# Graph attention: the softmax chain over two turns, sums 24 and additions 32 chunks behind the scores, and a ring of six groups of gathered rows

### What does this kernel compute?

```python
def gat_conv(x, src, dst, W, a_src, a_dst, b, n_nodes):
    h = x @ W
    alpha_src = h @ a_src
    alpha_dst = h @ a_dst
    e = jax.nn.leaky_relu(alpha_src[src] + alpha_dst[dst], NEG_SLOPE)
    m = jax.ops.segment_max(e, dst, num_segments=n_nodes)
    ex = jnp.exp(e - m[dst])
    s = jax.ops.segment_sum(ex, dst, num_segments=n_nodes)
    alpha = ex / (s[dst] + EPS)
    out = jax.ops.segment_sum(alpha[:, None] * h[src], dst, num_segments=n_nodes)
    return out + b
```

### Which lines change?

In a GAT stage, the weights of a group are now taken from PSUM at the start of the next turn instead of at the end of the same one; the sums follow the scores by 24 chunks instead of 16, and the additions by 32 instead of 20. The gathered rows lie in a ring of six groups instead of three, with a helper class that counts the landings. The edge weights and chunk scales get a PSUM tensor of their own in these stages. ScalarE takes the exponential ahead of the fourth quad of a turn rather than behind the third, and its quads are shifted: with 24 chunks between scores and sums, turn g holds quads 4g - 5 to 4g - 2 instead of 4g - 4 to 4g - 1. The other edge stages use the new helper with rings of three.

```diff
+RING = 6
...
+            self.by_edge_ps, self.by_edge_at = (psum(ctx, "by_edge_ps", [P, G + R]), 0) if heads == 1 else (self.small, 2 * G)
...
-            rows = [sbuf(ctx, f"rows{n}", [P, G, ROW1]) for n in range(SLOTS)]
+            gathers = Gathers([sbuf(ctx, f"rows{n}", [P, G, ROW1]) for n in range(RING)])
...
-            AFTER = {1: "score", 3: "last", 5: "running", 7: "shift", 11: "scales", 14: "weights"}
+            SUMS_BEHIND, ADDS_BEHIND = G + 2 * QUAD, 2 * G
...
+                    for g in range(NG + 2):
+                        slot = g % SLOTS
+                        scores, scaled = g < NG, 1 <= g <= NG
+                        picks = 1 <= g < NG - 1
...
+                            c = g * G + k - ADDS_BEHIND
...
+                            if inside(c):
+                                add(c, at[k % QUAD])
+                            if scaled and k == 1:
+                                weights(g - 1)
+                            if scores and k == 1:
+                                score(g)
+                            if scores and k == 4:
+                                sm.dve_last(dve, chain, g, slot)
+                            if scores and k == 7:
+                                sm.dve_running(dve, chain, g, slot)
+                            if scores and k == 10:
+                                sm.dve_shift(dve, chain, g, slot)
+                            if scores and k == 14:
+                                sm.dve_scales(dve, g)
...
-                            if sums:
-                                one_hot(g - 1, (slot - 1) % SLOTS, j)
-                            if scores and j == 2:
+                            if j == 3 and g < NG:
                                 sm.act_exp(act, g)
...
+                            quad = g * QUADS + j + 1 - SUMS_BEHIND // QUAD
+                            if inside(quad * QUAD):
+                                one_hot(quad)
...
+                            c = g * G + k - SUMS_BEHIND
+                            if inside(c):
+                                quad, n = divmod(c, QUAD)
+                                if n == 0:
+                                    pe.wait_ge(hot_ready, quad + 1)
+
+                                    wait(pe, added, (quad - QUADS + 1) * QUAD)
...
+                            if scores and k == 2:
+                                sm.pe_turn(pe, g)
+                            if scores and k == 5:
+                                sm.pe_by_head(pe, g)
+                            if scores and k == 8:
+                                sm.pe_by_row(pe, g, g % SLOTS)
+                            if scores and k == 15:
+                                sm.pe_by_edge(pe, g)
```

More of the change, by code:

```diff
@@ L1144, in pe_by_edge @@
             pe.wait_ge(self.exps_ready, g + 1)
-            nc.tensor.transpose(self.small[:, 3 * G:3 * G + R], self.exps[:, 0:P], ident[0:R, 0:R])
+            nc.tensor.transpose(self.edge_weights(), self.exps[:, 0:P], ident[0:R, 0:R])
             pe.wait_ge(self.begun, 1)
             pe.wait_ge(self.scales_ready, g + 1)
-            nc.tensor.matmul(self.small[:, 2 * G:3 * G], self.pick_feature, self.scales[:], start=True, stop=True).then_inc(self.by_edge, 1)
+            nc.tensor.matmul(self.chunk_scales(), self.pick_feature, self.scales[:], start=True, stop=True).then_inc(self.by_edge, 1)
         def act_exp(self, act, g):
@@ L1154, in edge_weights @@
         def edge_weights(self):
-            return self.small[:, 3 * G:3 * G + self.rows]
+            return self.by_edge_ps[:, self.by_edge_at + G:self.by_edge_at + G + self.rows]
         def chunk_scales(self):
[L1158 to L1179, removed]
+            return self.by_edge_ps[:, self.by_edge_at:self.by_edge_at + G]
@@ new lines, in build, with __init__, of, landed @@
+    rows_in = [[nc.alloc_semaphore(f"rows_in{n}_{j}") for j in range(QUADS)] for n in range(RING)]
+    fills = [0] * RING
+    class Gathers:
+        def __init__(self, rows):
+            self.rows, self.before = rows, list(fills)
+            for slot in range(len(rows)):
+                fills[slot] += len(range(slot, NG, len(rows)))
+        def of(self, g):
+            return self.rows[g % len(self.rows)]
+        def landed(self, eng, g, j):
+            slot = g % len(self.rows)
+            eng.wait_ge(rows_in[slot][j], (self.before[slot] + g // len(self.rows) + 1) * (16 * QUAD))
+        def run(self, pool, used, per_group, table):
+            for g in range(NG):
+                slot = g % len(self.rows)
+                for k in range(G):
+                    if k % QUAD == 0:
+                        wait(pool, used, (g - len(self.rows)) * per_group + (k // QUAD + 1) * per_group // QUADS)
+                    pool.indirect_dma_start(out=self.rows[slot][:, k, :], out_offset=None, in_=table[:, :],
+                                            in_offset=bass.IndirectOffsetOnAxis(ap=src_idx[:, g * G + k:g * G + k + 1], axis=0)
+                                            ).then_inc(rows_in[slot][k // QUAD], 16)
@@ L1191, in edges_gat @@
         with Phase() as ctx:
-            passes[0] += 1
             begun = sem(ctx, "begun")
             sm = Softmax(ctx, 1, begun)
-            rows = [sbuf(ctx, f"rows{n}", [P, G, ROW1]) for n in range(SLOTS)]
+            gathers = Gathers([sbuf(ctx, f"rows{n}", [P, G, ROW1]) for n in range(RING)])
             local = sbuf(ctx, "local", [P, NCH])
@@ L1210, in edges_gat @@
             distance, hot_ready, summed, added = (sem(ctx, n) for n in ("distance", "hot_ready", "summed", "added"))
-            AFTER = {1: "score", 3: "last", 5: "running", 7: "shift", 11: "scales", 14: "weights"}
+            SUMS_BEHIND, ADDS_BEHIND = G + 2 * QUAD, 2 * G
+            inside = lambda c: 0 <= c < NCH
             with nc.Block() as block:
@@ L1234, in _ @@
                 def _(pool):
-                    pool_gathers(pool, summed, QUADS, table1, rows)
+                    gathers.run(pool, summed, QUADS, table1)
                 @block.vector
@@ L1266, in pick_first, with add, score, weights @@
                                 dve.wait_ge(first, done[0])
-                    def add(g, slot, k, at):
+                    def add(c, at):
+                        g, k = divmod(c, G)
                         if k % QUAD == 0:
-                            dve.wait_ge(summed, g * QUADS + (k // QUAD + 1))
-                        wait(dve, added, g * G + k)
+                            dve.wait_ge(summed, c // QUAD + 1)
+                        wait(dve, added, c)
                         win = acc[0:ROW1, 0, ds(at, P)]
-                        nc.vector.scalar_tensor_tensor(win, win, sm.rescale[slot][0:ROW1, k:k + 1], window[0:ROW1, k // QUAD, k % QUAD, :],
+                        nc.vector.scalar_tensor_tensor(win, win, sm.rescale[g % SLOTS][0:ROW1, k:k + 1], window[0:ROW1, k // QUAD, k % QUAD, :],
                                                        ALU.mult, ALU.add).then_inc(added, 1)
-                    def body(g, slot, scores=True, sums=True):
-                        behind = (slot + 1) % SLOTS
+                    def score(g):
+                        for j in range(QUADS):
+                            gathers.landed(dve, g, j)
+                        chain.link(nc.vector.tensor_tensor(raw_score[:], gathers.of(g)[:, :, HID], dst_score[g % SLOTS][:], ALU.add))
+                        nc.vector.scalar_tensor_tensor(sm.score[:], raw_score[:], SLOPE, raw_score[:], ALU.mult, ALU.max).then_inc(sm.score_ready, 1)
+                    def weights(g):
+                        slot, twice = g % SLOTS, copies[:, ds(g * G, G)]
+                        dve.wait_ge(sm.by_edge, g + 1)
+                        nc.vector.tensor_tensor(weight[slot][:], sm.edge_weights(), twice, ALU.mult)
+                        nc.vector.scalar_tensor_tensor(minus[slot][:], sm.edge_weights(), -1.0, twice, ALU.mult, ALU.mult)
+                        nc.vector.tensor_copy(sm.rescale[slot][:], sm.chunk_scales()).then_inc(sm.weights_ready, 1)
+                    pick_first(0, 0)
+                    pick_first(G, 1)
+                    for g in range(NG + 2):
+                        slot = g % SLOTS
+                        scores, scaled = g < NG, 1 <= g <= NG
+                        picks = 1 <= g < NG - 1
                         if scores:
@@ L1282, in body @@
                         for k in range(G):
[L1283 to L1287, removed]
-                                if k % 4 == 0:
-                                    ahead = load_bases(base, g * G + (k + G), 4, DVE_ONLY)
-                                pick(g * G + (k + G), k, behind, ahead[k % 4])
@@ L1291, in body @@
[L1291 to L1322, removed]
+                            c = g * G + k - ADDS_BEHIND
+                            if inside(c) and k % QUAD == 0:
+                                at = load_bases(base, c, QUAD, DVE_ONLY)
@@ new lines, in _ @@
```

(79 more changed lines are left out.)

### Where does the old version spend its time?

One profiled execution on the slowest core, in us unless ns is written; L12 is line 12 of the kernel. 1 busy time (PEld: TensorE's weight loads), 2 busy tenths in 40 slices (PEclk: granted clock), 3 DMA queues, 4 the chain that ended last, 5 costly groups with the idle time before them and its releaser, 6 DMA issues. The chain is left out here.

```text
span 11729.7 us, 157598 instructions
## 1 busy us (share of the span) xinstructions
PE 7571.2 (65%) x37268; PEld 5683.9 (48%) x37268; DVE 7155.8 (61%) x26085; ACT 4310.2 (37%) x11172; POOL 8314.1 (71%) x8474
## 2 busy tenths in 40 slices
PE   5444444544444446777777788888888866666666
PEld 3333333433333336777777765666666642222224
DVE  5556565655556566777777776555555564444444
ACT  3555555545555554555555554111111120000000
POOL 3777777577777774777777734777777757777775
PEclk6555555555555557999999998778877877777676
DMA  3111111111111115555555533333333331111112
GB/s 74 32 32 32 32 32 32 30 41 32 31 32 32 32 32 154 163 159 158 158 159 158 160 100 103 103 103 106 103 103 103 95 116 52 52 52 52 52 53 80
DMA packets 757322, 945.18 MB, mean 81 GB/s; under 512 B 257569, under 2 KB 541041, under 8 KB 742950
## 3 DMA queue, kind: packets, MB, share of 16 engines
q0 software_dynamic: 292864, 549.20, 18.2%
q1 hardware_dynamic: 463542, 385.89, 10.8%
HBM read 854.68 MB, written 94.97 MB: 81 GB/s over the span
## 5 line engine op out<-in xcount | busy, mean ns | idle before, releaser
L1177 POOL DMA_INDIRECT rows<-table,src_idx x3328 | 3199.9, 962 | 1265.2 <-issue 1158.1
L1177 POOL DMA_INDIRECT rows<-kv_rows,src_idx x1664 | 1663.0, 999 | 510.7 <-issue 509.2
L1177 POOL DMA_INDIRECT rows<-zs_rows,src_idx x1664 | 1627.2, 978 | 518.6 <-issue 510.1
L1177 POOL DMA_INDIRECT rows<-h_rows,src_idx x1664 | 1624.9, 977 | 519.3 <-issue 483.1
L1366 PE MATMUL window<-hot,rows 128*66 128x128 f32 x6656 | 1648.4, 420 | 359.8 <-ACT hot L1340 359.2
L1366 PEld LDWEIGHTS window<-hot,rows 128*66 128x66 f32 x6656 | 1275.8, 223 | 467.9 <-ACT hot L1340 439.8
L1340 ACT ACTIVATE hot<-hot,weight,minus 128x128 f32<-128x128 f32 x3328 | 1369.7, 481 | 215.5 <-DVE rescale L1314 194.6
L1253 DVE SCALAR_TENSOR_TENSOR picked<-consts,local,acc 128x128 f32<-128x128 f32 x3328 | 1142.2, 343 | 359.6 <-issue 341.6
L2418 PEld LDWEIGHTS window<-hot,rows 128*128 128x128 f32 x3328 | 567.3, 257 | 1467.9 <-DMA rows<-h_rows,src_idx 1425.0
L2418 PE MATMUL window<-hot,rows 128*128 128x128 f32 x3328 | 672.3, 364 | 856.6 <-DMA rows<-h_rows,src_idx 821.0
L2385 DVE TENSOR_TENSOR acc<-acc,window 128x128 f32 x1664 | 479.9, 288 | 1127.0 <-PE count L2419 1122.4
(11 more groups left out here) (230 smaller groups left out, 14953.5 us busy)
## 6 DMA issues: line engine op xcount, KB each, us to landing
q_win<-q_rows SPq DMA_DIRECT2D x1664, 64.0 KB
start<-start_row SPq DMA_DIRECT2D x104, 1024.0 KB
rows<-table,src_idx POOLq DMA_INDIRECT x3328
rows<-kv_rows,src_idx POOLq DMA_INDIRECT x1664
rows<-zs_rows,src_idx POOLq DMA_INDIRECT x1664
rows<-h_rows,src_idx POOLq DMA_INDIRECT x1664
x<-xn SPq DMA_DIRECT2D x75, 224.0 KB
x<-x SPq DMA_DIRECT2D x75, 224.0 KB
```

What stands on the lines that cost most here:

```text
L1177: pool.indirect_dma_start(out=rows[slot][:, k, :], out_offset=None, in_=table[:, :], in_offset=bass.IndirectOffsetOnAxis(ap=src_idx[:, g * ...
```

### What were the times without the change?

| what | us |
|---|---|
| median of three runs (11727.0 to 11740.15) | 11733.07 |
| the profiled execution, its own time | 11731.65 |
| its span in the trace | 11729.7 |
| GpSimd busy | 8314.1 (71%) |
| VectorE busy | 7155.8 (61%) |
| TensorE busy | 7571.2 (65%) |
| ScalarE busy | 4310.2 (37%) |

### Did it help?

Change in run time: +0.85%.

The changed kernel took 11832.57 us (median of 7 runs, 11819.87 to 11841.36) against 11733.05 us of the kernel before (8 runs): a ratio of 1.0085, 95% interval 1.0073 to 1.0096, or about 100 us more.

What follows compares the result with a forecast made beforehand. The prediction took GpSimd's gathers to bound the GAT stages, unchanged at 208 groups of 20.2 us; 11733 us plus 6 us of drain gave about 11739 us. It predicted 11738 us, range 11718 to 11760.

Steps and rivals of the forecast that it cites:

- GpSimd sets the pace and waits for no buffer: Both GAT stages: GpSimd idles 1027.2 us before gathers, all issue, about 0.3 us each, with no buffer wait.
- the change makes no gather cheaper, so that 208 groups at 20.2 us stay as they are: GAT stages: gathers of 1.263 us, 16 a group, neither cheaper nor fewer, so no gain on the path.
- VectorE, with 6.2 us of slack a group, would only reach its wait for the rows sooner: GAT stages: shorter stalls on VectorE only bring forward its wait for gathered rows, about 6.2 us a group.
- the drain at a stage's end grows by 2.9 us: End of each GAT stage: six quads instead of five follow the last exponential, about +2.9 us each, +6 us in all.
- The way to end slower that the prediction named: GAT stages: a queue waits late each turn, overrunning VectorE's slack by 0.3 us a group; 9% for slower by over 0.2%.

### Why was the prediction wrong?

The main cause of the 100 us: gathers, GpSimd's indirect DMAs of 128 rows, wait for picks, the VectorE operations that look up the destinations' scores, and the new order let more of a pick fall into a gather's start. A pick compares an iota (the numbers 0 to 127) in SBUF and reads scores from the accumulator tensor, in SBUF too. Where such a pick runs 0.12 us after a gather's start, the gather mostly takes longer by the rest of the pick. Between 1200 and 2200 us, 175 of 773 gathers of the changed kernel met a pick so and took 0.169 us longer; before, 147 of 791 did and took 0.051 us longer. The scan that makes the shifts, which also reads two SBUF tensors, did the same to 32 gathers by 0.166 us, where before it cost 44 gathers 0.023 us.

It is shown by taking one SBUF operand away. With the iota copied to PSUM once a stage, the changed kernel took 11670.12 us and the kernel before 11665.4 us, so that the two differ by 4.7 us instead of 100, and a gather 944 and 945 ns instead of 993 and 962. About 14 us of either gain are not the picks': with the edit, one gather at each stage's start no longer took the 8.3 or 8.6 us that it had taken in both kernels.

Why it recurs group after group: VectorE begins the work of a group when the last rows land, which is at a median 0.05 us (0.07 us after the change) behind the start of a gather of a later group. From there its picks run at nearly fixed distances (medians of 0.34, 0.88, 2.73, 3.27, 4.02 us before; 0.35, 0.89, 1.99, 3.11, 3.65 us after) and the gathers 1.25 us apart. In that stretch all 47 groups of the changed kernel have a gather of over 0.99 us, and 33 of 49 before. A group took 20.19 us before and 20.70 us after, and 0.51 x 208 is 106 us.

The Trainium skill, SBUF — State Buffer, section "SBUF: two separate sides", describes such a wait: a port pair that VectorE and GpSimd share under an exclusive lock, which a VectorE operation with two SBUF inputs takes against a GpSimd operation that reads SBUF. The traces agree that a gather waits to the pick's end (0.169 us of waiting where 0.174 us of the pick was left, in the changed kernel) and that with one input in PSUM it doesn't (197 meetings, no delay). They don't bear out, for a gather, that the pair is held for the whole instruction: 53 picks that began 0.12 to 0.16 us into a gather's 0.94 us delayed nothing, and neither were they delayed.

Point by point:

- That GpSimd sets the pace and waits for no buffer: right. It issued back to back before and after, and with a ring of four instead of six the changed kernel took 11838.23 us against 11832.57 us, so the larger ring did neither harm nor good.
- That the change makes no gather cheaper, so that 208 groups at 20.2 us stay as they are: this step failed. No gather became cheaper, but each became dearer on average, 993 ns instead of 962, and a group took 20.70 us. The step took the duration of a gather as given by GpSimd alone, and it is 0.94 us only when VectorE leaves it in peace. The mean of 962 ns in the kernel before already lay 18 ns over the undisturbed gather (4.5 ns of them by two gathers of 8.3 and 8.6 us, and 17 ns gone with the iota in PSUM), a sign that was there to read: the shortest and the median gather took 940 and 944 ns.
- That VectorE, with 6.2 us of slack a group, would only reach its wait for the rows sooner: its wait did grow, to about 7.0 us a group, but that its order of work therefore costs nothing was wrong by the same fault. One memset of 485 ns a group in the kernel before, well inside the slack, made it 80 us slower, because the later picks moved against the gathers: VectorE still waited 1266.0 us for rows, but a gather took 983 ns instead of 962.
- That the drain at a stage's end grows by 2.9 us, one more quad behind the last exponential: right in kind and small. Six quads followed it instead of five. From the last group's scores to ScalarE's table load of the next stage, the second GAT stage took 24.27 us before (4469.09 to 4493.36) and 28.41 us after (4576.11 to 4604.52), so 4.1 us: 2.85 us for the quad, and the rest because the exponential itself came 1.3 us later behind the scores.
- The way to end slower that the prediction named, slack overrun on VectorE for 11,800 us, came near in its time and is not what happened: VectorE's wait for rows in the two stages rose, from 1281.8 to 1451.6 us.

The next stage's table load in the timeline of the kernel before:

```profile
4493.36 1.28 ACT L783 ACT_TABLE_LOAD   x1 [4.21 <-PEq L1212]
```

The last scores, the last exponential and that load after the change:

```profile
4576.11 0.18 DVE L1291 TENSOR_TENSOR raw_score<-rows,dst_score 128x16 f32<-128x16 f32 x1 [9.27 <-DMA rows<-table,src_idx]
...
4582.91 0.31 ACT L1154 ACTIVATE exps<-expo 16x129 f32<-16x129 f32 x1 [9.07 <-DVE expo L1114]
...
4604.52 1.28 ACT L784 ACT_TABLE_LOAD   x1 [4.21 <-PEq L1222]
```

Two things stay open. First, some picks in a gather's start don't delay it at all, and what VectorE did just before sorts them. In the kernel before, between 250 and 4800 us, 151 picks began within about 0.05 us of a gather's start and behind at least 0.1 us of VectorE's idle time: none delayed its gather. Another 55 began there directly behind other VectorE work: 54 delayed it, by 0.22 us in the mean, where 0.23 us of the pick was left. One of each, in the timeline of the kernel before:

```profile
1616.14 1.18 POOL L1177 DMA_INDIRECT rows<-table,src_idx  x1 [0.30 <-issue]
1616.15 0.34 DVE L1253 SCALAR_TENSOR_TENSOR picked<-consts,local,acc 128x128 f32<-128x128 f32 x1
...
1635.18 0.94 POOL L1177 DMA_INDIRECT rows<-table,src_idx  x1 [0.30 <-issue]
1635.19 0.35 DVE L1253 SCALAR_TENSOR_TENSOR picked<-consts,local,acc 128x128 f32<-128x128 f32 x1 [0.32 <-issue]
```

In the changed kernel 402 picks began so behind other work, of which 392 delayed their gather by over 0.1 us, and only 5 behind idle time: the new order put more gathers under picks of the kind that delays. With the memset of 485 ns the split is less clean, as only 166 of 308 picks behind other work delayed their gather by over 0.1 us. Why idle time ahead makes a pick harmless no run shows. Second, four gathers of the kernel before between 1200 and 2200 us took 0.74 us more with no pick but a scan over 16 elements running 0.12 us into them. What a gather reads at that moment, its indices or something else, no run here shows.

### What carries over to other kernels?

An engine that sets the pace has a rate of its own only as long as nothing contends for what it reads: compare the mean of its instructions with their shortest, and look for what runs across the long ones, before calling the work of another engine free. Where GpSimd issues gathers back to back and VectorE reads two SBUF tensors at a time, put one operand in PSUM if there is a bank to spare: here this gave 52 us (0.46%) to the kernel before, some 14 us of them in two gathers at the stages' starts, and it left 4.7 us between the two orders of VectorE's work. Without that, a reordering off the critical path is also a change of phase, and can lose more than it was to bring.

### What was not expected of the hardware?

A gather of 0.94 us was held up by a VectorE instruction of 0.34 us on data that it doesn't share, by up to 0.28 us between 1200 and 2200 us of the changed kernel, and hardly ever unless that instruction was running 0.12 us into the gather. Moving one of two SBUF operands to PSUM ended it and cost VectorE nothing (343 and 342 ns a pick). Two memsets of 59 ns delayed nothing behind them, while one of 485 ns, in a single partition, moved the picks behind it and cost the kernel 80 us.
